# A graph network's edge stage: the gate's sum and its sigmoid as one instruction each over two PSUM banks

### What does this kernel compute?

```python
def _L0_gnn_ref(x, edge_index, edge_attr, W1, b1, W2, b2, Wg, bg, gamma, beta):
    src, dst = (edge_index[0], edge_index[1])
    ei = jnp.concatenate([x[src], edge_attr], axis=-1)
    core = jnp.maximum(ei @ W1 + b1, 0.0) @ W2 + b2
    gate = jax.nn.sigmoid(ei @ Wg + bg)
    msg = gate * core
    agg = jax.ops.segment_sum(msg, dst, num_segments=x.shape[0])
    out = agg + x
    mu = jnp.mean(out, axis=-1, keepdims=True)
    var = jnp.var(out, axis=-1, keepdims=True)
    return (out - mu) * jax.lax.rsqrt(var + EPS) * gamma + beta

def hop(h, _):                       # layer 1, twice
    msg = h[row] * norm[:, None]
    return (jax.ops.segment_sum(msg, col, num_segments=n), None)

x = _layernorm(x + _L0_gnn_ref(x, edge_index, edge_attr_64, ...))
x = _layernorm(x + _L1_gnn_ref(x, edge_index, W, b))
```

### Which lines change?

`add_gate` and `open_gate` handled a group's gate in two halves, each of 128x512 elements (one PSUM bank), and each half had its own count of `gate_added` and `gate_ready`. Now each is one instruction of 128x1024 elements; the sum reads two adjacent banks. `gate_added` and `gate_ready` count groups, and all that wait on them follow: POOL's gather, PE's `gate_product`, ACT's `open_gate`, DVE's `message`. `gate_product` still signals each half, but the sum waits for both.

```diff
-                gather(p_table, gathered, 2, 0, "p_gathered", "gate_added", 2, g)
+                gather(p_table, gathered, 2, 0, "p_gathered", "gate_added", 1, g)
...
             def gate_product(turn, s, g):
 
+                wait_count(pe, S["gate_added"], g)
                 for half in range(2):
-                    wait_count(pe, S["gate_added"], 2 * g + half - 1)
                     for j in range(2 * half, 2 * half + 2):
...
-                pe.wait_ge(S["gate_added"], 2 * NG)
+                pe.wait_ge(S["gate_added"], NG)
...
             def open_gate(turn, s, g):
-                for half in range(2):
-                    act.wait_ge(S["gate_added"], 2 * g + half + 1)
-                    rows = gate[:, 2 * half:2 * half + 2, :]
-                    nc.scalar.activation(rows, rows, ACT.Sigmoid).then_inc(S["gate_ready"], 1)
+                act.wait_ge(S["gate_added"], g + 1)
+                nc.scalar.activation(gate[:, :, :], gate[:, :, :], ACT.Sigmoid).then_inc(S["gate_ready"], 1)
...
             def add_gate(turn, s, g):
 
                 wait_count(dve, S["msg_ready"], 2 * g)
-                for half in range(2):
-                    dve.wait_ge(S["gate_product"], 2 * g + half + 1)
-                    tiles = slice(2 * half, 2 * half + 2)
-                    nc.vector.tensor_tensor(gate[:, tiles, :], banks[:, 2 + half, :].rearrange("p (j n) -> p j n", j=2),
-                                            gathered[:, s, tiles, H:H2], ALU.add).then_inc(S["gate_added"], 1)
+                dve.wait_ge(S["gate_product"], 2 * g + 2)
+                nc.vector.tensor_tensor(gate[:, :, :], banks[:, 2:4, :].rearrange("p b (j n) -> p (b j) n", j=2),
+                                        gathered[:, s, :, H:H2], ALU.add).then_inc(S["gate_added"], 1)
 
             def message(turn, s, g):
                 wait_count(dve, S["scattered"], TILES * (g - 1))
                 for half in range(2):
                     dve.wait_ge(S["core_done"], 2 * g + half + 1)
-                    dve.wait_ge(S["gate_ready"], 2 * g + half + 1)
+                    dve.wait_ge(S["gate_ready"], g + 1)
```

### What did one profiled run look like?

The page is one execution under the profiler, slowest core; times in us unless marked ns, Lnnn a source line. Parts: engine busy times, 40 slices in busy tenths (PEclk is TensorE's granted clock), DMA queues, the critical chain, the costliest instruction groups (busy, mean ns, idle before and its releaser), DMA issues.

```text
span 2717.4 us, 51300 instructions
## 1 busy us (share of the span) xinstructions
PE 2371.7 (87%) x16049; PEld 1835.9 (68%) x16049; DVE 2103.5 (77%) x5174; ACT 1492.4 (55%) x2727; POOL 1660.6 (61%) x1581
## 2 busy tenths in 40 slices
PE   7889999999999999999999983789888886989864
PEld 3479999999999998988889870344444443445533
DVE  6668888888889888888889997998777852254646
ACT  1157776777777776777767763544666640021214
POOL 0367777777777776767667652355555635666662
PEclk9989999999999999999999995999999997999987
DMA  6555555555555555555555533254465567657542
GB/s 211 205 158 161 163 164 160 168 161 162 167 160 167 166 171 160 158 167 168 171 161 169 166 111 99 72 141 120 119 154 133 150 177 261 210 168 234 186 126 80
DMA packets 302022, 435.33 MB, mean 160 GB/s; under 512 B 152850, under 2 KB 223908, under 8 KB 299220
## 3 DMA queue, kind: packets, MB, share of 16 engines
q0 software_dynamic: 90368, 281.11, 34.4%
q1 hardware_dynamic: 195756, 129.84, 16.2%
q10 hardware_dynamic: 15656, 21.30, 2.3%
HBM read 361.34 MB, written 70.80 MB: 159 GB/s over the span
## 4 chain that ended last, share of the span: by engine, by line
PE 59%; DVE 20%; issue 8%; ACT 7%; DMA 2%; another core or an unknown queue 2%; DVEq 1%; ACTq 0%; POOL 0%; SPq 0%
PE banks L946 15%; PE banks L1038 13%; PE banks L923 4%; PE banks L1051 4%; PE banks L1008 3%; PE banks L830 3%; DVE codes L1942 2%; PE banks L920 2%; DVE room L1729 2%; PE banks L921 2%; ACT counts L1375 2%; DVE hidden_lo L1710 2%; PE banks L934 2%; ACT hidden_hi L1239 2%; PE banks L933 2%
## 5 line engine op out<-in xcount | busy, mean ns | idle before, releaser
L771 POOL DMA_INDIRECT gathered<-p_table,src_t x784 | 805.9, 1028 | 424.1 <-DVE gate L1721 236.7
L771 POOL DMA_INDIRECT gathered<-hop_table,src_t x576 | 584.7, 1015 | 471.6 <-PE banks L1051 227.4
L946 PE MATMUL banks<-w_hi,hidden_hi 128*128 128x256 f32 x1568 | 461.8, 294 | 46.2 <-DVE hidden_lo L1710 40.2
L946 PE MATMUL banks<-w_lo,hidden_hi 128*128 128x256 f32 x1568 | 443.4, 283 | 0.0
L946 PE MATMUL banks<-w_hi,hidden_lo 128*128 128x256 f32 x1568 | 443.4, 283 | 0.0
L1375 ACT CAST counts<-banks 128x686 f32 (+3 forms) x382 | 295.6, 774 | 213.9 <-PE banks L1011 97.1
L1246 ACT CAST msg_hi<-room 128x512 fp32r<-128x512 f32 x392 | 241.8, 617 | 238.8 <-DVE room L1729 209.7
L1710 DVE SCALAR_TENSOR_TENSOR hidden_lo<-banks,hidden_hi 128x512 fp32r<-128x512 f32 x392 | 270.2, 690 | 119.8 <-issue 63.6
L946 PEld LDWEIGHTS banks<-w_hi,hidden_hi 128*128 128x128 f32 x1568 | 299.6, 191 | 66.4 <-DVE hidden_lo L1710 57.2
L1008 PE MATMUL banks<-codes,low_hot 128*128 128x343 f16 (+3 forms) x958 | 243.4, 336 | 112.1 <-DVE codes L1942 63.3
L1260 ACT ACTIVATE gate<-gate 128x512 f32<-128x512 f32 x392 | 241.7, 632 | 115.5 <-DVE gate L1721 110.6
(11 more groups left out here) (223 smaller groups left out, 5238.4 us busy)
## 6 DMA issues: line engine op xcount, KB each, us to landing
counts_saved<-counts SPq DMA_DIRECT2D x20, 1568.0 KB
ring<-counts_saved SPq DMA_DIRECT2D x20, 1568.0 KB
ea<-in_edge_attr SPq DMA_DIRECT2D x196, 128.0 KB
gathered<-p_table,src_t POOLq DMA_INDIRECT x784
p_table<-p_t ACTq DMA_DIRECT2D x48, 256.0 KB, 3.3
hop_table<-parts SPq DMA_DIRECT2D x12, 896.0 KB
gathered<-hop_table,src_t POOLq DMA_INDIRECT x576
x_saved<-x_room SPq DMA_DIRECT2D x7, 896.0 KB
```

What stands on the lines that cost most here:

```text
L771: pool.indirect_dma_start(out=rows[:, n % slots, j, :], out_offset=None, in_=table[:, :], in_offset=bass.IndirectOffsetOnAxis(ap=src_t[:, ...
L946: last = nc.tensor.matmul(banks[:, 4 + half, j % 2 * H:(j % 2 + 1) * H], lhs, rhs, start=False, stop=n == len(products) - 1, skip_group_ch ...
```

### How long did it take before?

| | before |
|---|---|
| median of 3 runs | 2721.83 us (2716.8 to 2726.94) |
| profiled execution, own time | 2719.55 us |
| its span | 2717.4 us |
| PE busy | 2371.7 us (87%) |
| DVE busy | 2103.5 us (77%) |
| ACT busy | 1492.4 us (55%) |
| POOL busy | 1660.6 us (61%) |
| `add_gate`, L1721, 392 instructions on DVE | 252.0 us, mean 680 ns |
| `open_gate`, L1260, 392 instructions on ACT | 241.7 us, mean 632 ns |

### Did it help?

Slower: a run takes 0.83% more time than it did.

| | before | with the change |
|---|---|---|
| median | 2721.86 us (10 runs, 2715.63 to 2728.1) | 2745.31 us (10 runs, 2735.49 to 2750.62) |
| ratio to before | 1 | 1.0083, 95% interval 1.0066 to 1.0100 |
| profiled execution | 2719.55 us, span 2717.4 | 2734.31 us, span 2732.2 |
| DVE busy, ACT busy | 2103.5 us, 1492.4 us | 2087.9 us, 1451.7 us |

The change makes the kernel 0.8% slower, although DVE and ACT do less: 15.6 and 40.7 us less busy time.

A forecast was written before the change was run, and what follows sets the result against it. TensorE was taken to bound steady early groups at 7.0 us, with the loop through DVE and ACT sharing the path later. Terms of 2, 11 and 5 us less 3 gave +15 us: 2737 us, range 2712 to 2768.

The forecast's parts named there:

- The sum of 15 us: Whole edge stage: 2 us early, 11 and 5 us later, less 3 us given back by DVE, +15 us.
- the early groups: Early edge stage: loop grows from 6.67 to about 6.9 us, under TensorE's 7.0; 70 groups lose 2 us.
- the mechanism: ACT and DVE: first sigmoid overlaps no add, so copy_ea and round_ea come 0.27 us later; lower_ea and messages follow.
- the costs of the merged instructions: Per group: whole sum about 1.2 us against 1.28 on DVE, whole sigmoid about 0.97 against 1.23 on ACT.
- the late groups: Later edge stage: PE holds about half the chain, the DVE and ACT loop much of the rest; delays cost 11 and 5 us.
- 41 waits: Later edge stage, DVE waiting for ea_split, 35.6 us in all: each grows 0.27 us, costing 11 us.
- near ties: Perhaps half of some 85 other late groups, near the tie, pay 0.13 us each: 5 us.
- DVE's saving: Where DVE never waits, some 40 groups save 0.08 us each on the merged sum, giving back 3 us.
- The way to the other side: DVE's order limits most groups, later ea_split hides behind window and node work: 16 us less, 2706 us; faster had chance 0.12.

### Why the time was forecast right and its place wrong

The forecast was 2737 us in a range of 2712 to 2768, slower at 0.50; the measured median is 2745.31 us against 2721.86, a ratio of 1.0083 (1.0066 to 1.0100). The direction and the range held. The sum of 15 us was made up of the wrong terms, and that it landed in the range is in part luck: it had 2 us in the early groups, where about 15 were lost, and 13 behind them, where nothing was lost.

**The main cause.** In halves, ACT began the first sigmoid while DVE still added the second half. Merged, the sigmoid starts only after the whole sum. The instructions behind it on ACT, copy_ea (the turned edge attributes out of PSUM) and round_ea (the next attributes rounded), come later, and with them DVE's lower_ea, which takes the rounding's remainder: 3.13 us after the sum's start where it was 2.76 (medians of the early groups). Behind lower_ea stand the messages and the next hidden values, so the loop from sum to sum grew from 6.59 to 7.26 us in the early groups, past the 7.0 us that TensorE needs. Before, a slow group (8.5 us) was followed by one of 6.6, and the average was 7.27. Now the next takes about 7.3, a slow group is not made good, and the average is 7.42. With the first sigmoid made to wait for the whole sum, and nothing else changed, the kernel took 1.032 times its time. With the changed kernel's sigmoid moved on ACT behind copy_ea and round_ea it took 0.994 instead of 1.008, and the kernel in halves, moved the same way, 0.990. So merging costs 0.8% with the sigmoid ahead of the two and 0.3% with it behind them: more than half of the cost is that of the order behind the sigmoid, going by the medians. No instruction became dearer than the pair that it replaced.

**Right: the mechanism.** The forecast named the lost overlap and followed it through copy_ea, round_ea and lower_ea. DVE's waits for the rounded edge attributes rose from 41 times and 35.6 us to 150 times and 92.6 us.

**Nearly right: the costs of the merged instructions.** The sum was put at 1.2 us and took 1.217. The Trainium skill gives (N + 151) / 0.96 ns for a float32 tensor_tensor add of N elements ("VectorE: DVE Perf Modes", "The TRN2 errata — SBUF-src ops pay a fixed extra latency per instruction"), which makes an estimate of 1224 ns for 1024; the trace agrees within 1%, though one operand here is in PSUM. The sigmoid was put at 0.97 us and took 1.061. The slope came from copies of 256 and 512 elements (0.41 and 0.57 us), whose shapes and sources differ, and it was too flat: from half a sigmoid (632 ns) to a whole one (1061) 512 elements cost 0.84 ns each. The Trainium skill has 0.833 ns per element, measured alike for 19 ScalarE functions ("ScalarE: Activation LUTs", "Step-by-step: what each stage is for"), and the trace agrees. So lower_ea came 0.37 us later, where 0.27 was forecast.

**Wrong: the early groups.** This is the step that failed. The forecast let the loop of 6.67 us grow to 6.9, under TensorE's 7.0, and gave the early stretch 2 us. It lost 15.1 us by group 98 of 196. Three things were missing. The first is the 0.1 us on the sigmoid. The second is a new wait ahead of the sum, which adds 0.32 us: the sum starts 0.92 us after the second hidden_lo where it had been 0.60, because it now needs both halves of the gate product, and TensorE's update for the second comes later than DVE is ready. These waits made 18.4 us in 71 early groups, against 1.5 us in 8. With the overlap gone but the sum in halves the 0.6 us stayed, so this wait belongs to the merged sum. With 0.35 from lower_ea and 0.32 from this wait the loop is 7.26 us. The third is the slow groups: in eight of the early ones ACT waited 1.3 to 1.4 us for a late update of TensorE's second hidden product, and these took 8.4 us each, 8.8 us in all above the usual 7.32. The forecast also took the early stretch as bound by TensorE alone, but there the kernel before already ran in steps of 6.6 and 7.4 to 8.5 us, mostly in turn, 7.27 on average. The short steps were its means to catch up, and the longer loop took them away. This last is read from the traces; no run tried it by itself.

**Wrong: the late groups.** 11 us for 41 waits and 5 us for near ties were forecast there, less 3 us of DVE's saving. The 41 waits were those of the whole stage: 10 of them lay before 870 us. From group 98 on the change lost nothing: the difference went from +15.1 to +13.8 us. The waits for the rounded attributes did grow there too. Why they cost nothing, whether the shorter sum repaid them or node work stood in their place, was not tried.

**The way to the other side** was that DVE's own order limits most groups and the saving of 0.08 us each counts: 2706 us. From group 98 on the trace fits this at most in part (-1.3 us), and earlier not at all.

**What stays open.** The size isn't given by lower_ea's place alone. With the overlap gone, four forms took 1.032 (both in halves), 1.025 (sigmoid whole), 1.013 (sum whole) and 1.008 (both whole), and lower_ea starts 3.28, 3.18, 3.22 and 3.13 us after the sum. In the two dear ones ACT waited 73 and 80 us for late updates of TensorE's second hidden product, and in the other two 28 and 12. With the loads of the edge attributes left out the one at 1.025 fell to 1.002 and these late updates all but went (2 groups over 2 us late, where it had been 56), while the kernel before fell only to 0.995. So the loads cost that form about 1.8% more than they cost the kernel before. The 0.67% that is left for a lower_ea 0.42 us later may be the longer loop itself, but the two stand on different chips and their traces show early groups 7.31 and 7.32 us apart. In the change itself late updates are few (8 over 2 us late, before 5), yet their groups lie 8.8 us above the usual step, beside an early loss of 14 us. On another chip they were 12, and before 7. How much the change would cost without the loads was not run, and how a load delays an update is not shown. Nor is the 0.3% settled that merging still costs with the sigmoid moved.

### What carries over to other kernels?

- Two half instructions on each of two engines in series are a pipeline of two stages. Merging both saves two fixed costs and gives up the overlap; ask what stands behind the second one on its engine. Here 0.07 us on DVE and 0.17 on ACT were saved per group and 0.37 lost to all that follows.
- Put work that others wait for ahead of work whose result is needed late. Moving the sigmoid behind two short copies made the unmerged kernel 1.0% (27 us) faster than before; the merge took 15.6 us off DVE's work and lost time.
- Where the chain says TensorE, look at the spread of single periods before counting on slack: steps of 6.6 and 8 us in turn are not the 7.0 us of a bound engine, and a loop that is shorter than the bound engine's pace is what makes a slow step good.

### What did the runs show of the hardware?

- The semaphore update of a matmul can come far behind its recorded start. The most common gap is 0.29 us; for the second hidden product it reached 2.87 us with the sum in halves behind a whole sigmoid, and the updates queued behind it then came about 0.04 to 0.06 us apart while TensorE's matmuls had started at their own pace all along. The Trainium skill says that the profiler estimates a matmul's end and that the update is pushed once PSUM has acknowledged the bytes ("Perfetto Trace Analysis", "Tensor Engine Instruction (MATMUL, LD_WEIGHTS)"). The records agree that the update, not the drawn end, is what a waiter sees.
- In that form these late updates hung on the loads of the edge attributes (second hidden product: 56 of 82 early groups over 2 us late with them, 2 of 87 without), and those of the gate product's first half did in part (79 of 84 early groups over 2 us late with them, 35 of 91 without). They are not the only cause: the unmerged kernel without the loads still had 3 of 88 over 2 us late.
- Chips differ by more than this change: the kernel before took 2722 and 2725 us on some and 2752 to 2754 us on others, while the ratio of the change, measured on the two faster ones, was 1.0083 and 1.0070.
